# A fused attention and feed-forward kernel on eight cores: key blocks moved ahead of other loads, one rounding and three products moved earlier

## The chip, the cores and the metric

The kernel runs on the 8 cores of one Trainium2 chip, four on each of its two dies. Every core runs the same program on its own share of the queries. Each core has TensorE (PE, matmuls), VectorE (DVE), ScalarE (ACT), GpSimd (POOL) and SyncE (SP), which here only issues DMA transfers, and 16 DMA engines. The metric is the device time in microseconds of the slowest core.

## What is computed

One transformer block on x of 2048 tokens x 512 features, batch 1, in float32:

```python
x = layernorm(x + attention(x, w_q, w_k, w_v, w_o))          # 16 heads of 32, rotary, causal, ternary weights
x = layernorm(x + ffn(x, w_gate, w_up, w_down, scales))      # int8 weights, 512 -> 2048 -> 512

# attention, each weight w replaced by its ternary form:
scale = clip(mean(|w| in groups of 128), 1e-8)
w     = scale * (+1 if w/scale > .5, -1 if w/scale < -.5, else 0)
q, k, v = heads(x @ w_q.T), heads(x @ w_k.T), heads(x @ w_v.T);  q, k = rope(q), rope(k)
y     = softmax(causal(q @ k.T * 32 ** -0.5)) @ v
out   = y @ w_o.T
# ffn:
out   = ((silu(x @ w_gate * s_gate) * (x @ w_up * s_up)) @ w_down) * s_down
```

## The kernel before

Core c owns the 256 queries c, c+8, c+16, ... Precision is kept by splitting a float32 operand into a rounded high part and a low remainder (names in `_hi`, `_lo`) and adding the products of the parts.

A first program (`project_program`, up to about 156 us) computes ternary weights, values, and rotated keys and queries of all tokens, and stores the keys to DRAM (`parts`) as 4 head groups x 4 blocks of 512 tokens, 768 KB each.

The second program (`attention_and_ffn_program`) is the one that is changed. Its engines run instruction lists written out by hand, tied by semaphores; the order of the code of an engine is its order on the chip.

- **Attention.** There are G = 4 head groups and NJ = 16 key tiles of 128 tokens in each, so NE = 64 steps, numbered e = 16 g + i. `LAST` is 48, the first step of the last group. Step e is: scores on TensorE (L938, with the mask, L943) into one of three pairs of PSUM banks; the exponential on ScalarE (L1162) into one of PR = 4 buffers (`at_probs`); the product with the values on TensorE (L968); and on VectorE the addition into `at_acc` (L1227), from which the softmax's denominators come (`sums`, L978). Tiles narrow with i, from 256 queries to 16. TensorE does scores two steps ahead of values. The exponential of step e waits for the addition and the values of step e-4.
- **After a group** VectorE inverts the sums (L1243) and writes y (`divide`, L1251). ScalarE rounds it to `y_hi` (`high`, L1126; its tile is called q_hi in the rows) and GpSimd takes the remainder `y_lo` (`low`, L883; q_lo in the rows). In between, at set steps, W_o is made ternary. The last group is split: queries 0-127 (`first`) are complete after step 55, queries 128-255 (`second`) after step 63.
- **Key blocks.** Block s = 4 g + b is needed from step 4 s. Six buffers hold them: xt_hi, xt_lo (each two halves), wk_hi, wk_lo. SyncE issues the load of block s (`load_keys`, L108) once the scores of the block that held the buffer are done. Block 8 goes to wk_hi, 9 to wk_lo, 10 to xt_hi, 11 to xt_lo, 12 to xt_hi, 13 to xt_lo, 14 to wk_hi and 15 to wk_lo. Blocks 6 to 15 are issued in this program.
- **Other loads** on the same queue: four quarters of the feed-forward weights (`w_i8`, 768 KB each, L856), the core's own x (`x_res`, 512 KB), the scales (`s_gu`, 16 KB) and s_down (`s_dn`, 256 KB). They all count on one semaphore, `io_loaded`. ScalarE waits for all seven before its first cast of feed-forward weights (`cast_early(0)`, L1142), which stands behind the exponential of step 57; TensorE waits for all seven before it adds x_res.
- **W_o and the norm.** When attention is over, TensorE runs `out_products(n, k)` (L1012), three products for region n of the output and head group k. Region 0 is queries 0-127, regions 1 and 2 are the two halves of the columns of queries 128-255. `sums` of the second half of queries stands between the products of group 0 and group 1. x_res is added (L1018); VectorE takes statistics (L1286) and normalises (L1299); x1 is transposed (L1024, `turn`) for the feed-forward part.
- **Feed-forward**: 16 chunks of 128 hidden features: gate and up products (L1057), silu and multiplications, down products (L1070); then the second norm and the store.

## Time and profile before

| | |
|---|---|
| three runs, median (lowest to highest) | 297.97 us (297.72 to 301.44) |
| the profiled execution | 298.8 us |
| its span on the slowest core (core 0) | 296.8 us; the eight cores 291.7 to 296.8 us |
| busy share of the span, core 0 | PE 90%, DVE 72%, ACT 46%, POOL 39% |

The execution's time is that of the slowest core and is 2.0 us longer than that core's span. In the page's 40 slices (7.4 us each) TensorE is at nine tenths or more from slice 3 on nearly throughout, and the DMA row reads 9 from about 133 us to 215 us, and next to nothing behind that. The rows of the trace used below give a start, a duration, and in brackets how long the engine had been idle before and who released it. Rows in which several instructions are merged name the form of the first.

### The profile page before, as it was taken

What the parts mean: (1) busy time and instruction counts of PE and PEld (TensorE: products, weight loads), DVE (VectorE), ACT (ScalarE), POOL (GpSimd) and SP (SyncE); (2) the same over time, 40 slices, a digit from 0 to 9 for tenths busy, and PEclk for the clock granted to TensorE, in tenths of its full rate; (3) what the DMA queues carried; (4) which work ended last, traced back from release to release, by engine and by line L of the source; (5) the groups of instructions that cost most, each with busy time, mean ns of one, the idle gap of its engine ahead of it and who ended that gap; (6) DMA issues with size and microseconds to landing.
All of it is one profiled execution on the core that took longest, in us unless ns stands there. A gap on an engine that the chain in (4) does not pass through costs nothing. (4 is left out here: it accounts for less than half of the span.)

```text
span 296.8 us, 5390 instructions; the slowest of 8 cores (291.7 to 296.8 us)
## 1 busy us (share of the span) xinstructions
PE 268.2 (90%) x2025; PEld 208.7 (70%) x2025; DVE 214.8 (72%) x336; ACT 136.8 (46%) x231; POOL 115.1 (39%) x110
## 2 busy tenths in 40 slices
PE   0779999989899999999999999998999999999990
PEld 0257677878567777777777767766777778899970
DVE  0499478969999899995646999999699745531135
ACT  1786583157120221165357557575575437232320
POOL 2269377699550059656000232040221104342114
PEclk9999999999999999999999999999999999999996
DMA  5963914278499923579999999999950000000001
GB/s 63 316 223 70 221 66 116 97 285 261 81 385 212 226 103 117 212 183 255 301 214 214 212 214 218 225 236 202 235 141 2 0 2 0 2 1 0 2 0 71
DMA packets 15001, 44.41 MB, mean 150 GB/s; under 512 B 1952, under 2 KB 2464, under 8 KB 13216
## 3 DMA queue, kind: packets, MB, share of 16 engines
q1 hardware_dynamic: 14976, 44.07, 58.6%
q8 instruction: 16, 0.26, 0.4%
q14 instruction: 9, 0.07, 0.1%
HBM read 29.38 MB, written 14.68 MB: 148 GB/s over the span
## 5 line engine op out<-in xcount | busy, mean ns | idle before, releaser
L1227 DVE TENSOR_TENSOR at_acc<-at_probs,at_acc 128x960 f32<-128x960 f32 (+14 forms) x60 | 49.0, 817 | 4.9 <-DVE at_acc L1227 0.5
L1162 ACT ACTIVATE at_probs<-ps 128x1024 f32<-128x1024 f32 (+7 forms) x64 | 38.3, 625 | 26.0 <-PE ps L943 14.2
L660 DVE TENSOR_TENSOR pj_run_max<-ps,pj_run_max 128x960 f32<-128x960 f32 (+14 forms) x60 | 39.8, 687 | 6.8 <-PE ps L448 6.2
L332 POOL TENSOR_TENSOR pj_rotated<-pj_rotated,pj_turned 128x512 f32<-128x512 f32 (+1 forms) x20 | 24.7, 1237 | 35.7 <-DVE pj_turned L648 35.6
L401 PE MATMUL ps<-wv_hi,xt_hi 128*128 128x512 f32 x64 | 29.9, 467 | 2.1 <-DVE wv_lo L617 2.1
L443 PE MATMUL ps<-pj_q_diag,pj_k_hi 128*128 128x256 f32 (+8 forms) x100 | 27.8, 345 | 2.1 <-DVE pj_run_max L656 1.2
L401 PE MATMUL ps<-xt_hi,wk_hi 128*128 128x512 f32 x64 | 28.2, 441 | 0.8 <-issue 0.8
L539 ACT ACTIVATE pj_k_hi<-pj_rotated 128x512 fp32r<-128x512 f32 x16 | 10.1, 633 | 39.0 <-POOL pj_rotated L332 39.0
L1367 DVE SCALAR_TENSOR_TENSOR v_all<-ps,s_gu,v_all 128x256 f32<-128x256 f32 x15 | 7.3, 484 | 27.4 <-PE ps L1057 25.8
L912 POOL TENSOR_TENSOR wv_lo<-v_all,wv_lo 128x256 fp32r<-128x256 f32 x15 | 14.3, 951 | 32.1 <-ACT wv_lo L1211 32.1
L401 PE MATMUL ps<-wv_lo,xt_hi 128*128 128x512 f32 x64 | 25.1, 393 | 0.0
L401 PE MATMUL ps<-xt_hi,wk_lo 128*128 128x512 f32 x64 | 25.1, 393 | 0.0
L401 PE MATMUL ps<-wv_hi,xt_lo 128*128 128x512 f32 x64 | 25.1, 392 | 0.0
L401 PE MATMUL ps<-xt_lo,wk_hi 128*128 128x512 f32 x64 | 25.0, 391 | 0.0
L316 POOL TENSOR_TENSOR v_all<-v_all,pj_run_max 128x512 f32<-128x512 f32 x12 | 16.7, 1393 | 20.6 <-DVE v_all L611 20.6
L443 PEld LDWEIGHTS ps<-pj_q_diag,pj_k_hi 128*128 128x128 f32 x100 | 18.4, 188 | 8.1 <-DVE pj_run_max L660 3.0
L968 PE MATMUL ps<-at_probs,v_all 128*32 128x256 f32 (+15 forms) x512 | 22.3, 286 | 0.6 <-issue 0.6
L873 POOL TENSOR_TENSOR at_w_abs<-at_w_abs,at_w_sign 128x512 f32<-128x512 f32 x4 | 5.6, 1397 | 43.0 <-DVE at_w_abs L1234 43.0
L386 PE MATMUL ps<-v_all,mean_of 128*128 128x512 f32 x24 | 13.7, 674 | 9.4 <-ACT v_all L503 9.4
L527 ACT ACTIVATE v_all<-ps 128x512 f32<-128x512 f32 x16 | 9.3, 590 | 26.8 <-PE ps L401 26.7
L346 POOL TENSOR_TENSOR pj_k_lo<-pj_rotated,pj_k_hi 128x512 fp32r<-128x512 f32 x16 | 21.1, 1325 | 0.0
L401 PEld LDWEIGHTS ps<-wv_hi,xt_hi 128*128 128x128 f32 x64 | 12.1, 189 | 6.2 <-DVE wv_lo L617 4.0
(165 smaller groups left out, 610.2 us busy)
## 6 DMA issues: line engine op xcount, KB each, us to landing
parts<-pj_k_hi SPq DMA_DIRECT2D x32, 256.0 KB, 6.2
parts<-pj_k_lo SPq DMA_DIRECT2D x16, 256.0 KB, 6.6
xt_hi<-parts SPq DMA_DIRECT2D x5, 768.0 KB, 13.1
xt_lo<-parts SPq DMA_DIRECT2D x5, 768.0 KB, 16.0
v_all<-w_t SPq DMA_DIRECT2D x12, 256.0 KB, 7.9
x_raw<-x_t SPq DMA_DIRECT2D x6, 512.0 KB, 7.1
w_i<-w_ffn SPq DMA_DIRECT2D x4, 768.0 KB, 17.9
wk_lo<-parts SPq DMA_DIRECT2D x3, 768.0 KB, 19.4
```

Of the source, the lines that this page charges most:

```text
L316: nc.gpsimd.tensor_tensor(w_abs[:, n % 4, :], w_abs[:, n % 4, :], w_sign[:, n % 4, :], ALU.mult).then_inc(quant_done, 1)
L332: nc.gpsimd.tensor_tensor(rotated[:, u % 3, 0:w], rotated[:, u % 3, 0:w], turned[:, u % 2, 0:w], ALU.add).then_inc(rope_done, 1)
L346: nc.gpsimd.tensor_tensor(to, rotated[:, u % 3, 0:w], hi.bitcast(F32), ALU.subtract).then_inc(split_lo, 1)
L386: nc.tensor.matmul(ps[:, 4 + n % 4, :], mean_of[:], w_abs[:, n % 4, :], start=True, stop=True).then_inc(mean_ready, 1)
L401: last = nc.tensor.matmul(to, lhs, rhs, start=(k == 0 and n == 0), stop=(k == KC - 1 and n == 2))
L443: nc.tensor.matmul(to, keys, q_diag[:, n * heads:(n + 1) * heads, g, TQ - made:], start=True, stop=False)
L539: nc.scalar.activation(k_hi[:, (b % 2) * G + g, :], rotated[:, u % 3, :], ACT.Copy).then_inc(split_hi, 1)
L660: nc.vector.tensor_tensor(there, here, there, ALU.max).then_inc(max_taken, 1)
L912: nc.gpsimd.tensor_tensor(fuse_lo[:, o % 2, :], fuse[:, o % 2, :], fuse_hi[:, o % 2, :].bitcast(F32), ALU.subtract).then_inc(fuse_lo_done, 1)
L968: last = nc.tensor.matmul(ps_y[rows, to, 0, seen(e)], v_all[:, j, g * P + h * HD:g * P + (h + 1) * HD], probs[:, e % PR, h, seen(e)], star ...
L1162: nc.scalar.activation(to, here[:, :, :, seen(e)], ACT.Exp, scale=SCALE).then_inc(exp_done, 1)
L1227: nc.vector.tensor_tensor(a, p, a, ALU.add).then_inc(added, 1)
```

## The change

Three pieces of code move; no instruction is added or removed, and nothing computed differs.

1. SyncE's loads follow a written list, `LOADS`. Blocks 8 and 9 change places, blocks 10, 11 and 12 go ahead of the third quarter of the feed-forward weights and block 13 ahead of the fourth, and x_res, s_gu and s_dn go behind the last key block.
2. For the third head group (g = 2) ScalarE's `high` moves from behind the exponential of step 62 to behind that of step 60, and GpSimd's `low` from behind step 63 to behind step 61 in its loop.
3. TensorE's `out_products(0, 1)` moves ahead of the wait and the `sums` of the second half of queries.

```diff
--- before.py
+++ after.py
@@ -730,6 +730,12 @@
 SG = 3
 
 
+
+LOADS = [("keys", 6), ("ffn", 0), ("keys", 7), ("ffn", 1), ("keys", 9), ("keys", 8), ("keys", 10), ("keys", 11),
+         ("keys", 12), ("ffn", 2), ("keys", 13), ("ffn", 3), ("keys", 14), ("keys", 15)]
+assert sorted(n for what, n in LOADS if what == "keys") == list(range(NS, G * NB))
+
+
 def attention_and_ffn_program(nc, out, parts, scales, s_down, w_ffn, x_own, v_all, tail_rows, mask, ident16, ones, mean_of,
                               k_slots, q_stack, wo_hi, wo_lo, y_hi, y_lo, w_i8, x_res, s_gu, s_dn, w_raw, ident, ps_all,
                               k_loaded, q_loaded, wo_loaded, io_loaded):
@@ -846,19 +852,17 @@
         with nc.Block() as block:
             @block.sync
             def _(sp):
-                for s in range(NS, G * NB):
-
-                    was = max(t for t in range(s) if slot_of(t) == slot_of(s))
-                    sp.wait_ge(scores_ready, NJ * (was // NB) + LAST_USE[was % NB] + 1)
-                    load_keys(sp, s, parts, k_slots, k_loaded)
-                    n = s - NS
-                    if n < w_ffn.shape[0]:
+                for what, n in LOADS:
+                    if what == "keys":
+
+                        was = max(t for t in range(n) if slot_of(t) == slot_of(n))
+                        sp.wait_ge(scores_ready, NJ * (was // NB) + LAST_USE[was % NB] + 1)
+                        load_keys(sp, n, parts, k_slots, k_loaded)
+                    else:
                         sp.dma_start(w_i8[:, n], w_ffn[n]).then_inc(io_loaded, 16)
-                    elif n == w_ffn.shape[0]:
-                        sp.dma_start(x_res[:], x_own).then_inc(io_loaded, 16)
-                    elif n == w_ffn.shape[0] + 1:
-                        sp.dma_start(s_gu[:], scales).then_inc(io_loaded, 16)
-                        sp.dma_start(s_dn[:], s_down.unsqueeze(0).to_broadcast([P, C])).then_inc(io_loaded, 16)
+                sp.dma_start(x_res[:], x_own).then_inc(io_loaded, 16)
+                sp.dma_start(s_gu[:], scales).then_inc(io_loaded, 16)
+                sp.dma_start(s_dn[:], s_down.unsqueeze(0).to_broadcast([P, C])).then_inc(io_loaded, 16)
                 for t in range(QT):
                     sp.wait_ge(result_done, t + 1)
                     sp.dma_start(out[t], result[:, t, :]).then_inc(stored, 16)
@@ -901,7 +905,7 @@
                     if e in LOW_AT:
                         low_weights(LOW_AT[e])
                     g, i = divmod(e, NJ)
-                    if g and i == 15:
+                    if g and i == (13 if e >= LAST else 15):
                         low(g - 1)
                 low_of_first()
                 for t in range(QT):
@@ -1078,9 +1082,9 @@
                 pe.wait_ge(w_lo_done, KC)
                 pe.wait_ge(y_lo_done, G - 1)
                 out_products(0, 0)
+                out_products(0, 1)
                 pe.wait_ge(halves_added, 1)
                 sums(G - 1, (G - 1) % 2, second, NE)
-                out_products(0, 1)
                 out_products(0, 2)
                 pe.wait_ge(io_loaded, 16 * (w_ffn.shape[0] + 3))
                 residual(0)
@@ -1171,7 +1175,7 @@
 
                         act.wait_ge(sums_ready, G - 1)
                         nc.scalar.activation(moved[:], ps_y[:, (G - 2) % 2], ACT.Copy).then_inc(moved_out, 1)
-                    if g and i == (14 if e >= LAST else 15):
+                    if g and i == (12 if e >= LAST else 15):
                         high(g - 1)
                     if e in CAST_AT:
                         cast_early(CAST_AT[e])
```

**SyncE**, from the load that follows block 7 and the second quarter of the weights. Before (L108 are key blocks, L856 feed-forward weights; three key blocks follow):

```order
L108 DMA wk_hi<-parts 96x2048
L856 DMA w_i<-w_ffn 128x1536
L108 DMA wk_lo<-parts 96x2048
L856 DMA w_i<-w_ffn 128x1536
L108 DMA xt_hi<-parts 96x2048
L858 DMA x_res<-x_own 128x1024
L108 DMA xt_lo<-parts 96x2048
L860 DMA s_gu<-scales 128x32
L861 DMA s_dn<-s_down 128x512
L108 DMA xt_hi<-parts 96x2048
L108 DMA xt_lo<-parts 96x2048
```

With the change (L862 are the feed-forward weights), behind the load of block 9, which now comes first:

```order
L108 DMA wk_hi<-parts 96x2048
L108 DMA xt_hi<-parts 96x2048
L108 DMA xt_lo<-parts 96x2048
L108 DMA xt_hi<-parts 96x2048
L862 DMA w_i<-w_ffn 128x1536
L108 DMA xt_lo<-parts 96x2048
L862 DMA w_i<-w_ffn 128x1536
L108 DMA wk_hi<-parts 96x2048
L108 DMA wk_lo<-parts 96x2048
L863 DMA x_res<-x_own 128x1024
L864 DMA s_gu<-scales 128x32
L865 DMA s_dn<-s_down 128x512
```

Two of the four weight loads and the three small loads now stand behind key blocks that they stood ahead of.

**ScalarE**, from the exponential of step 60 (64 queries) on. Before:

```order
L1162 ACTIVATE at_probs<-ps 128x4x64
L1162 ACTIVATE at_probs<-ps 128x4x48
L1142 ACTIVATE xt_hi<-w_i 128x1024
L1162 ACTIVATE at_probs<-ps 128x4x32
L1126 ACTIVATE q_hi<-at_y 128x256
L1162 ACTIVATE at_probs<-ps 128x4x16
L1133 ACTIVATE q_hi<-at_y 128x128 x2
```

With the change:

```order
L1166 ACTIVATE at_probs<-ps 128x4x64
L1130 ACTIVATE q_hi<-at_y 128x256
L1166 ACTIVATE at_probs<-ps 128x4x48
L1146 ACTIVATE xt_hi<-w_i 128x1024
L1166 ACTIVATE at_probs<-ps 128x4x32
L1166 ACTIVATE at_probs<-ps 128x4x16
L1137 ACTIVATE q_hi<-at_y 128x128 x2
```

The rounding of the third group's y (q_hi<-at_y, 256 queries) now stands ahead of the exponentials of steps 61 to 63 and of one cast (xt_hi<-w_i).

**TensorE**, from the last values to the addition of x_res in region 0. Before:

```order
L968 MATMUL ps<-at_probs,v_all 32x16 x4
L1012 MATMUL ps<-wv_hi,q_hi 128x512
L1012 MATMUL ps<-wv_hi,q_lo 128x512
L1012 MATMUL ps<-wv_lo,q_hi 128x512
L978 MATMUL ps<-at_acc,ones 32x128 x4
L1012 MATMUL ps<-wv_hi,q_hi 128x512
L1012 MATMUL ps<-wv_hi,q_lo 128x512
L1012 MATMUL ps<-wv_lo,q_hi 128x512
L1012 MATMUL ps<-wv_hi,q_hi 128x512
L1012 MATMUL ps<-wv_hi,q_lo 128x512
L1012 MATMUL ps<-wv_lo,q_hi 128x512
L1018 MATMUL ps<-x_res,ident 128x512
```

With the change:

```order
L972 MATMUL ps<-at_probs,v_all 32x16 x4
L1016 MATMUL ps<-wv_hi,q_hi 128x512
L1016 MATMUL ps<-wv_hi,q_lo 128x512
L1016 MATMUL ps<-wv_lo,q_hi 128x512
L1016 MATMUL ps<-wv_hi,q_hi 128x512
L1016 MATMUL ps<-wv_hi,q_lo 128x512
L1016 MATMUL ps<-wv_lo,q_hi 128x512
L982 MATMUL ps<-at_acc,ones 32x128 x4
L1016 MATMUL ps<-wv_hi,q_hi 128x512
L1016 MATMUL ps<-wv_hi,q_lo 128x512
L1016 MATMUL ps<-wv_lo,q_hi 128x512
L1022 MATMUL ps<-x_res,ident 128x512
```

Six products instead of three now stand ahead of the sums (ps<-at_acc).

## Rows read from the trace of the kernel before

**Rows 1.** Cores: span of each and mean granted TensorE clock; three of the eight.

```profile
core 0: 296.8 us, clock 0.992
core 1: 296.7 us, clock 0.984
core 2: 292.3 us, clock 0.990
```

**Rows 2.** Windows, core 0, attention stage and first half of the tail.

```profile
156.00:244.00 88.00, 83.10 (x1023) 63.84 (x1023) 72.94 (x105) 53.18 (x93) 16.00 (x15) 1.00 0.74 160
```

**Rows 3.** Timeline, TensorE, core 0: start us, us, the instructions, [idle before <-releaser].

```profile
156.57 0.71 PE L938 MATMUL ps<-q_stack,xt_hi 100*128 100x256 f32 x4 [0.45 <-PEq L210]
...
191.85 0.74 PE L938 MATMUL ps<-q_stack,wk_hi 100*128 100x256 f32 x4
...
196.40 0.39 PE L968 MATMUL ps<-at_probs,v_all 128*32 128x240 f32 x2 [0.57 <-issue]
...
206.82 0.74 PE L938 MATMUL ps<-q_stack,xt_lo 100*128 100x256 f32 x4 [1.15 <-DMA xt_lo<-parts]
...
211.82 0.74 PE L938 MATMUL ps<-q_stack,xt_hi 100*128 100x256 f32 x4 [0.50 <-DMA xt_hi<-parts]
...
229.07 0.47 PE L1012 MATMUL ps<-wv_hi,q_hi 128*128 128x512 f32 x1 [0.52 <-POOL q_lo L883]
...
230.61 0.43 PE L978 MATMUL ps<-at_acc,ones 128*32 128x128 f32 x8 [0.62 <-DVE at_acc L1227]
...
231.77 0.39 PE L1012 MATMUL ps<-wv_hi,q_hi 128*128 128x512 f32 x1
...
232.46 1.02 PE L1018 MATMUL ps<-x_res,ident 128*128 128x512 f32 x2
```

**Rows 4.** Timeline, VectorE, core 0.

```profile
211.02 0.69 DVE L1232 SCALAR_TENSOR_TENSOR at_w_sign<-ps,at_w_sign 128x512 f32<-128x512 f32 x1 [2.03 <-PE ps L988]
...
226.18 0.41 DVE L1251 TENSOR_TENSOR at_y<-at_moved,at_inv 128x256 f32<-128x256 f32 x1
226.51 1.15 DVE L1227 TENSOR_TENSOR at_acc<-at_probs,at_acc 128x384 f32<-128x384 f32 x2
...
228.44 0.77 DVE L1227 TENSOR_TENSOR at_acc<-at_probs,at_acc 128x256 f32<-128x256 f32 x1
...
237.93 0.43 DVE L1286 BATCH_NORM_STATS2 at_stats<-ps 128x6 f32<-128x256 f32 x1 [0.79 <-PE ps L1012]
```

**Rows 5.** Timeline, TensorE, core 2: first scores, and sums of the last group.

```profile
154.20 0.71 PE L938 MATMUL ps<-q_stack,xt_hi 100*128 100x256 f32 x4 [0.45 <-PEq L210]
...
226.14 0.43 PE L978 MATMUL ps<-at_acc,ones 128*32 128x128 f32 x8 [0.60 <-DVE at_acc L1227]
```

**Rows 6.** Timeline, SyncE's DMA issues, core 0: key blocks 8 and 15.

```profile
173.55 0.30 SPq L108 DMA_DIRECT2D wk_hi<-parts  x1
...
201.04 0.30 SPq L108 DMA_DIRECT2D wk_lo<-parts  x1
```

**Rows 7.** DMA issues, core 0, of the same two: size, us from issue to landing.

```profile
wk_hi<-parts SPq DMA_DIRECT2D x1, 768.0 KB, 13.3
...
wk_lo<-parts SPq DMA_DIRECT2D x1, 768.0 KB, 20.5
```

**Rows 8.** Timeline, TensorE, core 1: sums of the last group.

```profile
228.88 0.53 PE L978 MATMUL ps<-at_acc,ones 128*32 128x128 f32 x8 [0.61 <-DVE at_acc L1227]
```

**Rows 9.** Windows, core 1: busy us, granted clock, DMA.

```profile
230.00:232.00 2.00, 2.00 (x6) 1.58 (x5) 1.52 (x4) 1.14 (x2) 0.00 (x0) 0.50 0.00 0
```

**Rows 10.** Timeline, ScalarE, core 0.

```profile
222.46 1.05 ACT L1142 ACTIVATE xt_hi<-w_i 128x1024 fp32r<-128x1024 int8 x1
...
226.38 0.33 ACT L1162 ACTIVATE at_probs<-ps 128x192 f32<-128x192 f32 x1 [0.47 <-DVE at_acc L1227]
...
227.71 0.42 ACT L1126 ACTIVATE q_hi<-at_y 128x256 fp32r<-128x256 f32 x1
```

**Rows 11.** Timeline, GpSimd, core 0.

```profile
228.20 0.72 POOL L883 TENSOR_TENSOR q_lo<-at_y,q_hi 128x256 fp32r<-128x256 f32 x1 [9.42 <-ACT q_hi L1126]
```

## The prediction

> **What bounds the kernel now.** I read the spans of the cores first, because the time is the slowest core's: core 0 (296.8) and core 1 (296.7) lead, core 2 is at 292.3 [rows 1]. Then core 0's windows: in the 88 us of attention and the start of the tail TensorE is busy 83.1 and VectorE 72.9 us, while the DMA engines work 0.74 of the time [rows 2]. TensorE has few holes, so I listed them in its timeline [rows 3]: 0.57 us at 196.40 that is put to nothing, 1.15 us until key block 11 lands (206.82), 0.50 for block 12 (211.82), 0.52 for the third group's y_lo (229.07) and 0.62 for VectorE's additions before the last sums (230.61). The timelines of the other cores show which of these are theirs too. Core 2 waits for no key. From its first scores to its last sums it takes 226.14 - 154.20 = 71.94 us [rows 5]; core 0 takes 230.61 - 156.57 = 74.04 [rows 3], 2.10 more. The chain of waits goes through VectorE just before the last sums and through TensorE behind them.
>
> Core 1 loses its time elsewhere. From its last sums (228.88, [rows 8]) to its end (296.7, [rows 1]) are 67.8 us; on core 2 they are 292.3 - 226.14 = 66.16. In 230 to 232 core 1's granted clock is 0.50 [rows 9], which is 1.2 GHz instead of 2.4. So that drop costs 1.66 us, and it comes right behind the same two holes, the last one 0.61 us [rows 8].
>
> **The key loads.** The loads stand in one queue that is full. The wait at 206.82 is block 11 landing. In the new order the two last weight quarters and x_res (768, 768 and 512 KB) no longer stand ahead of it. A wait of 1.15 us is gone if the block comes that much earlier, and 2 MB of a queue that moves 160 GB/s averaged over 88 us [rows 2] are over 10 us, so it goes with room, and block 12 likewise. What replaces it? Block 8 now stands behind block 9. It was issued at 173.55 [rows 6] and took 13.3 us [rows 7], so it landed at 186.85; TensorE wants it at 191.85 [rows 3]. One more block of 768 KB costs 4.9 us at that average, and less in a window in which the queue is full, as the average takes in 23 idle us: over the busy 0.74 it is 3.6 us. It lands at 190.5, 1.4 us in time. Block 9 is issued earlier and is needed four steps later.
>
> What is the wait worth? VectorE, which sets the pace, idled 2.03 us at 211.02 for a product that TensorE made late [rows 4]. TensorE's lateness there is the hole at 196.40 and the wait at 206.82. Lower bound of the gain on core 0: the key wait alone, 1.15. Upper bound: core 0 becomes core 2, 2.10. I take 1.15, because the hole at 196.40 is no key wait and nothing in the change removes it. The 0.50 at 211.82 I cost at nothing, since VectorE was still behind there. On the other cores, none of which waits for keys in its own timeline, this part is worth 0.
>
> **x_res and the scales last.** All seven io loads now end with the queue. The queue's end was block 15's landing, 201.04 + 20.5 = 221.5 [rows 6, 7]; the bytes are the same, so now s_dn lands then. ScalarE asks for it behind the exponential of step 57, at 222.46 before [rows 10], at 221.3 with 1.15 us gained. It may wait 0.2 us. Its next exponential has some 1.4 us before TensorE needs it (an estimate from the two score steps in between, 0.7 us each as at 191.85 [rows 3]), so this costs 0.
>
> **The rounding two steps sooner.** VectorE writes that y from 226.18 to 226.59 [rows 4]. ScalarE now comes to it behind step 60 and waits until 226.65, where before it began the exponential of step 61 at 226.38 [rows 10]. So steps 61 to 63 end 0.3 to 0.6 us later. VectorE's additions for them come after 228.44 [rows 4], so it does not notice, but the last value products do, and TensorE is free for W_o at about 228.9 instead of waiting until 229.07. The wait for y_lo thus turns into one for ScalarE and brings only 0.1 to 0.2 us, which counts for nothing, since the sums behind it wait for VectorE anyway.
>
> It moves GpSimd's subtraction too, and this I do count. Before, it ran 228.20 to 228.92 [rows 11], and VectorE's addition of step 60, issued at 228.44, took 0.77 us, though the two larger ones before it took 1.15 together [rows 4]. Now ScalarE is done at 226.65 + 0.42 = 227.07, and GpSimd starts at 227.14. The addition of step 59 has then just begun (second half of 226.51 to 227.66); GpSimd runs behind it, beside the reciprocal, and is done before step 60's addition. That takes 0.35 us off VectorE's chain to the last sums. Bounds: 0.4 gained, or 0.3 lost if GpSimd comes first and holds up step 59's addition. The Trainium skill (SBUF — State Buffer, Who interferes with whom) has the rule for this: an addition with both inputs in SBUF and a GpSimd instruction that reads SBUF exclude each other, and the first to start keeps the port for its whole length. The trace agrees with the exclusion, at 228.44; which comes first it cannot show.
>
> **Three products ahead of the sums.** Three products of 512 columns take 232.46 - 231.77 = 0.69 us [rows 3]. They now fall into the wait for VectorE: from 228.9, six take 1.4 us, to 230.3, and the sums would start at 230.61 - 0.35 = 230.26. What is behind the sums comes 0.69 earlier. It is on the path: VectorE waits 0.79 us for TensorE's last W_o products at 237.93 [rows 4], and 0.69 fits into that. Tail in all: 0.69 + 0.35 = 1.04 us on every core (bounds 0.4 and 1.1).
>
> **The clock.** The two holes ahead of core 1's drop, 0.5 and 0.6 us, shrink to about 0.1 to 0.3 each. I take it that the drop goes (1.66 us on core 1). Lower bound 0. The skill (TensorE: Matmul & The Clock Gate, Why this matters for your kernels) speaks against this: only idle time much longer than these holes should bring the clock down. By that rule the holes are not the cause and the drop stays, which is rival A.
>
> **The sum.** Core 0: 296.8 - 1.15 - 1.04 = 294.6. Core 1: 296.7 - 1.66 - 1.04 = 294.0. The slowest core is 294.6, 2.2 less, and the profiled execution of 298.8 becomes 296.6. That execution stood 0.3% over the median of 297.97, so for the median I say 297.97 - 2.2 = **295.8 us**.
>
> **Rivals.**
> - A. The clock drop stays, or comes on another of the slow cores. Core 1 ends at 296.7 - 1.04 = 295.7 and sets the time: gain 1.1, so 296.9. For it: core 0 had the same two holes and no drop, so they alone don't decide. Against: on core 1 they stand right ahead of it.
> - B. Core 0's hole at 196.40 goes too, as part of the crowding of the DMA engines. Core 0 ends at 293.7, core 1 at 294.0: gain 2.8, so 295.2. For it: core 2, which waits for no key, has no time lost there, as its 71.94 us say [rows 5].
> - C. Little change: GpSimd comes first and takes 0.3 off the tail's 0.69, and in most executions another core than 0 is slowest, which gains 0.4 alone: 297.6.
> - D. Slower. ScalarE stands at cast_early until s_dn, the last of the queue, lands, with the exponentials of steps 58 to 63 queued behind. It decides when s_dn lands later than 221.3 + 1.4 = 222.7; each us beyond is a us on that core. To lose the 2.2 gained and 1 us more it must land at about 225.9, 4.4 us later than block 15 did: 299.0. For it: s_gu and s_dn are many small pieces, and block 15 had nothing behind it. Against: the bytes are the same, and a faster queue than core 0's, as on the other cores, has more room.
>
> **Numbers.** Forecast 0.40, A 0.22, B 0.12, C 0.14, D 0.08, and 0.04 for something else, of either sign. The range reaches from B with half a us of scatter, 294.6, to just over C, 298.0, and leaves out D and half of the rest. About 2%, 6 us, is what a measurement of this kernel can tell from no change; no case but the unnamed ones comes near, hence faster 0.02, same 0.96, slower 0.02.
>
> **What would show it.** No wait for xt_lo or xt_hi on core 0's TensorE between 190 and 220, and VectorE's wait before w_sign of the last weight rows down from 2.03 to about 0.9. Block 8 landing at 190 to 191. cast_early(0) starting at 221 to 222. q_hi<-at_y starting within 0.1 us of the end of VectorE's write of y. Step 60's addition at 0.42 instead of 0.77. Six products ahead of the last sums, with a wait under 0.3 us before them. From last sums to the end 65.5 us on every core instead of 66.2 (67.8 with the drop). The prediction is wrong if core 0 waits at block 8, if ScalarE waits over 1.5 us for io_loaded, or if the clock still falls around 228 to 232 on a slow core.

## The result and the profile after

| | before | changed |
|---|---|---|
| median, us (lowest to highest), executions in alternation | 300.86 (297.72 to 307.58), 11 | 296.38 (295.11 to 296.98), 11 |
| ratio changed / before, 95% interval | | 0.989 (0.986 to 0.993) |
| profiled execution, its slowest core's span | 298.8, 296.8 (core 0) | 296.98, 295.0 (core 4) |
| spans of the eight cores | 291.7 to 296.8 | 291.7 to 295.0 |

The ratios leave out executions over 1.5% above their kernel's fastest, and the counts of cores below leave out four (310.0, 317.78, 318.15 and 323.99 us) in which two or four cores of one die ran at mean clocks of 0.82 to 0.95. In the later series of the kernel before, which have the span of every core, the long executions are, but for 310.0, ones in which one to three single cores lost time (see the base, below). If that holds for the three long ones here, whose spans are not recorded, the ratio understates the change, and the medians show it more fully. By the ratio the changed kernel is 1.1% faster, which is clear of no change but under 2%. The executions of the kernel before spread over 10 us, those of the changed one over 2. Of the 88 spans of single cores in the 11 changed executions none is above 297.5 us.

Two measures are used from here on, for each core: A is the time from the first scores of attention to the last `sums`, B from there to the core's end. All lines behind the written list have numbers four higher than before: L942 is the scores, L982 the sums, L1231 VectorE's addition, L1166 the exponential, L1130 `high`, L887 `low`.

The spans of the cores (span, mean granted TensorE clock) say which core sets the time:

```profile
core 0: 292.0 us, clock 0.994
core 1: 293.8 us, clock 0.990
...
core 4: 295.0 us, clock 0.992
```

Core 4 sets it only because it starts attention last. Its timeline of TensorE (start, us, instructions, idle before and releaser) has the first scores at 157.43, where core 0 has them at 154.47:

```profile
157.43 0.71 PE L942 MATMUL ps<-q_stack,xt_hi 100*128 100x256 f32 x4 [0.45 <-PEq L210]
...
227.18 0.42 PE L972 MATMUL ps<-at_probs,v_all 128*32 128x32 f32 x16 [0.34 <-ACT at_probs L1166]
227.53 0.50 PE L1016 MATMUL ps<-wv_hi,q_hi 128*128 128x512 f32 x1
...
228.81 0.39 PE L1016 MATMUL ps<-wv_lo,q_hi 128*128 128x512 f32 x1
229.50 0.42 PE L982 MATMUL ps<-at_acc,ones 128*32 128x128 f32 x8 [0.31 <-DVE at_acc L1231]
```

So A is 229.50 - 157.43 = 72.07, against 74.04 on core 0 before [rows 3] and 71.94 on core 2 [rows 5]. It is 72.04 to 72.08 on all eight cores. B is 295.0 - 229.50 = 65.50, and 65.46 to 65.60 on all eight; it was 66.2, or 67.8 where the clock dropped (cores 1, 5 and 7 of that execution). The two holes of TensorE are now 0.34 and 0.31 us, where they were 0.52 and 0.62 [rows 3], and the first waits for ScalarE's exponential instead of GpSimd.

Core 0, where the kernel before waited for keys, is busy without a gap from 190 to 212 us (columns: stretch, length, busy us of PE, weight loads, DVE, ACT and POOL with their counts, granted clock, DMA share, GB/s):

```profile
190.00:212.00 22.00, 22.00 (x305) 17.13 (x305) 20.18 (x28) 15.42 (x26) 5.35 (x5) 1.00 0.70 199
```

Before, the same stretch held 0.57 without a name, 1.15 for block 11 and 0.50 for block 12 [rows 3]. VectorE's wait for the weight product, 2.03 us [rows 4], is gone too: its row has no bracket, so no idle time is shown ahead of it.

```profile
206.80 0.69 DVE L1236 SCALAR_TENSOR_TENSOR at_w_sign<-ps,at_w_sign 128x512 f32<-128x512 f32 x1
```

Core 2 of the kernel before, which waited for no key, has the same instruction without a wait as well:

```profile
206.54 0.69 DVE L1232 SCALAR_TENSOR_TENSOR at_w_sign<-ps,at_w_sign 128x512 f32<-128x512 f32 x1
```

One thing became worse. The chain that ends last on core 0 (start, us, what) shows the addition of step 59 at 1.03 us:

```profile
222.29 0.56 DVE at_acc L1231
222.90 0.04 issue
222.95 1.03 DVE at_acc L1231
...
224.77 0.35 DVE at_acc L1231
```

and the timelines of ScalarE and GpSimd say what stood beside it:

```profile
222.41 0.42 ACT L1130 ACTIVATE q_hi<-at_y 128x256 fp32r<-128x256 f32 x1 [0.87 <-DVE at_y L1255]
...
222.90 0.73 POOL L887 TENSOR_TENSOR q_lo<-at_y,q_hi 128x256 fp32r<-128x256 f32 x1 [9.54 <-ACT q_hi L1130]
```

GpSimd began at 222.90, VectorE's addition 0.04 us later. Step 60's addition is down from 0.77 [rows 4] to 0.35, as was forecast, but step 59's, of 320 columns, takes 0.5 us longer and pays more than that back.

### The profile page after: what moved, and what is told of

Same layout as the page of the kernel before. It is cut to its first block and busy times, and to the rows that moved or that the text cites. A ratio compares the mean times of both kernels' runs of the same rounds, so it can differ in the third digit from the quotient of the medians.

```text
span 295.0 us, 5390 instructions; the slowest of 8 cores (291.7 to 295.0 us)
## 1 busy us (share of the span) xinstructions
PE 268.8 (91%) x2025; PEld 209.0 (71%) x2025; DVE 214.7 (73%) x336; ACT 137.1 (46%) x231; POOL 114.5 (39%) x110
## 5 line engine op out<-in xcount | busy, mean ns | idle before, releaser
L1231 DVE TENSOR_TENSOR at_acc<-at_probs,at_acc 128x960 f32<-128x960 f32 (+14 forms) x60 | 49.1, 819 | 4.9 <-DVE at_acc L1231 0.5
L1166 ACT ACTIVATE at_probs<-ps 128x1024 f32<-128x1024 f32 (+7 forms) x64 | 38.5, 624 | 23.0 <-DVE at_acc L1231 12.4
L386 PE MATMUL ps<-v_all,mean_of 128*128 128x512 f32 x24 | 14.6, 717 | 10.0 <-ACT v_all L503 10.0
```

The lines of the kernel that those rows point to most:

```text
L386: nc.tensor.matmul(ps[:, 4 + n % 4, :], mean_of[:], w_abs[:, n % 4, :], start=True, stop=True).then_inc(mean_ready, 1)
L1166: nc.scalar.activation(to, here[:, :, :, seen(e)], ACT.Exp, scale=SCALE).then_inc(exp_done, 1)
L1231: nc.vector.tensor_tensor(a, p, a, ALU.add).then_inc(added, 1)
```

## The experiments

The experiments were built on this theory: three separate gains (key waits, 0.69 us of products, a clock drop caused by the pair of holes) and one loss (GpSimd against VectorE). The rivals: the clock drops for another reason, the rounding pays, the new place of s_dn costs.

### One part at a time

**The loads alone.** The kernel before with the list `LOADS` and the SyncE loop of the change.

> The kernel before with the new order of loads alone; rounding and products as before. Read on each core: A, from the first scores to the last sums (71.94 us on an undisturbed core before, 74.04 on core 0, which waited for keys), and B, from the last sums to the core's end (66.16; 67.8 with a clock drop). Theory (the loads take away key waits and nothing else): A 71.9 to 72.0 on every core, B 66.2, holes of 0.52 and 0.61 us still ahead of and behind the first W_o products; against the kernel before 0.3 to 2 us faster in the median, since only executions with a full queue gain. Rival 1 (the loads bring nothing that lasts, the gain is the clock's and the tail's): same time as before. Rival 2 (the small loads at the end hold ScalarE): A over 72.5 on a core with a full queue. On the clock: if the two holes bring it down, some cores show a mean clock of 0.984 and B of 67.8 here, at the rate of before (3 of 8 in its profile).

Measured: 298.36 us (297.56 to 299.12, 12 executions), the kernel before beside it 300.84 (297.24 to 310.0, 23), ratio 0.998 (0.995 to 1.002). A is 71.90 to 71.93 on all eight cores; the two holes stand on all of them; B is 66.15 to 66.36 on five and 67.75 to 67.84 on cores 0, 1 and 7. Core 0's TensorE and its windows:

```profile
226.91 0.47 PE L1016 MATMUL ps<-wv_hi,q_hi 128*128 128x512 f32 x1 [0.53 <-POOL q_lo L887]
...
228.45 0.43 PE L982 MATMUL ps<-at_acc,ones 128*32 128x128 f32 x8 [0.60 <-DVE at_acc L1231]
...
229.20 0.63 PE L1016 MATMUL ps<-wv_hi,q_lo 128*128 128x512 f32 x1
```

```profile
222.00:229.00 7.00, 5.70 (x92) 4.32 (x93) 6.30 (x15) 2.99 (x8) 1.28 (x2) 1.00 0.01 2
229.00:236.00 7.00, 7.00 (x31) 5.50 (x31) 4.22 (x8) 3.69 (x5) 0.55 (x1) 0.76 0.00 0
```

A product of 512 columns takes 0.63 us instead of 0.40 behind 229.1, on an engine that is busy throughout. So the list takes away the key waits and nothing else, and evens A out over the cores. By the ratio it is not clear of no change; what it gains, 2.5 us between the medians, lies in the long executions of the kernel before.

**Loads and products, without the rounding.** The change with

```diff
-                    if g and i == (13 if e >= LAST else 15):
+                    if g and i == 15:
                         low(g - 1)
...
-                    if g and i == (12 if e >= LAST else 15):
+                    if g and i == (14 if e >= LAST else 15):
                         high(g - 1)
```

> The changed kernel with the rounding of the third group's y put back to its old place: new loads and the three products ahead of the last sums. Theory (the sooner rounding cost something, since GpSimd's subtraction starts 0.04 us ahead of VectorE's addition of step 59 and holds it up): A 71.94, B 65.46, sum 137.40, 0.13 us less than with the whole change (137.53), so the same or faster by 0.1 us; step 60's addition at 0.77 again, step 59's at 0.49. Rival (the rounding was needed to start the six products in time): A 72.2 or more, because TensorE reaches the sums after VectorE. On the clock: one hole of 0.5 us is left ahead of the products and under 0.1 ahead of the sums; if the pair of holes brings the clock down, fewer drops than in the run with the loads alone; if the holes are not the cause, as many.

Measured: 296.65 us (295.64 to 299.4, 12), ratio 0.994 (0.991 to 0.998), 1.7 less than the loads alone in the same series of alternating executions. B accounts for 0.7 of that. A is 71.92 to 71.96 and B 65.43 to 65.54, so A + B is 137.4, against 137.55 with the whole change: the rounding costs 0.13 us. The hole before the W_o products is 0.53 as before, that before the sums is gone. Core 4 is the exception, with A at 72.39. Its ScalarE and TensorE:

```profile
222.97 1.06 ACT L1146 ACTIVATE xt_hi<-w_i 128x1024 fp32r<-128x1024 int8 x1 [1.96 <-DMA s_dn<-s_down]
```

```profile
224.46 0.74 PE L942 MATMUL ps<-q_stack,wk_lo 100*128 100x256 f32 x4 [0.49 <-ACT at_probs L1166]
```

ScalarE stood 1.96 us for s_dn, 0.49 of it reached TensorE. That is the mechanism of rival D. The time that ScalarE can stand before TensorE waits, its cover, is 1.47 us here (1.96 - 0.49).

**The rounding alone.** The kernel before with the new places of `high` and `low` only (the two `if` lines above, the other way round).

> The kernel before with the sooner rounding alone. Theory: A is 72.07 on a core that waits for no key (0.13 more than 71.94), B 66.16: slightly slower than before. Step 59's addition takes about 1.0 us instead of 0.49, step 60's 0.35 instead of 0.77. Rival (the rounding saves the wait for y_lo of 0.52 us, as the hole before the W_o products suggests): A 71.4 to 71.8.

Measured: 298.87, one execution. The holes are 0.34 (ScalarE's exponential) and 1.00 (VectorE), A 72.03 to 72.05 on the seven cores without a key wait, B 66.2, or 67.7 to 67.8 on cores 1, 3 and 5. The rounding gives nothing by itself: TensorE comes to the sums earlier and waits there longer. TensorE of core 5, where the clock fell:

```profile
227.12 0.63 PE L984 MATMUL ps<-at_acc,ones 128*32 128x128 f32 x8 [0.99 <-DVE at_acc L1233]
```

**The products alone.**

```diff
                 out_products(0, 0)
+                out_products(0, 1)
                 pe.wait_ge(halves_added, 1)
                 sums(G - 1, (G - 1) % 2, second, NE)
-                out_products(0, 1)
```

> The kernel before with three W_o products ahead of the last sums alone. Theory: A 71.94 to 72.0 (the six products from 0.52 us of waiting for y_lo on end just before VectorE is ready) and B 65.46, 0.70 less than before. Rival (the products delay the sums by their own length, so that B's gain is paid for in A): A 72.3 to 72.6.

Measured: 299.63, one execution. B is 65.46 to 65.52 on all cores, with no drop in the tail, though the 0.53 hole is still there. A is 71.92 to 71.96 on six cores, though core 7 of them waits 0.31 for a key block, and 72.63 and 76.18 on cores 2 and 4, which wait 0.83 and 1.40. Core 4's TensorE, and its windows before and behind:

```profile
205.80 0.74 PE L944 MATMUL ps<-q_stack,xt_lo 100*128 100x256 f32 x4 [1.40 <-DMA xt_lo<-parts]
```

```profile
198.00:205.00 7.00, 6.40 (x96) 4.91 (x84) 6.48 (x9) 4.36 (x9) 0.00 (x0) 1.00 1.03 226
206.00:212.00 6.00, 6.00 (x42) 4.30 (x41) 2.12 (x5) 1.52 (x5) 0.00 (x0) 0.56 1.04 228
```

A key wait of 1.40 us was followed by a granted clock of 0.56 over the next 6 us, near its level of 1.2 GHz, and A became 4.2 us longer. So a key wait can cost three times its own length, the fall of the clock behind it included. This the profile before did not show: core 0's waits there drew no drop.

### The clock

Over the profiles so far, the clock fell right behind the start of the last sums on 9 of 24 cores of the kernels before, loads alone and rounding alone, and on 0 of 24 of the change, loads and products, and products alone. The nine have 1.1 to 1.4 us of idle time of TensorE there: holes of 0.53 and 0.60, or 0.34 and 1.00 with the rounding alone. The other three kernels have 0.5 to 0.7. On all nine cores the granted clock came down within 0.8 us of the start of the sums, behind it. The products could still do this in another way than by the holes. So the next kernel leaves all parts of the work where the loads-only kernel has them, and puts products that nobody reads into the two holes:

```diff
                 pe.wait_ge(y_lo_done, G - 1)
...
+                pe.wait_ge(cast_by_act, len(CAST_AT))
+                idle_products(2)
                 out_products(0, 0)
                 pe.wait_ge(halves_added, 1)
                 sums(G - 1, (G - 1) % 2, second, NE)
```

(`idle_products(2)` is two products of 512 columns; two more stand behind `out_products(0, 0)`, ahead of the wait for the additions. They read `xt_hi`, so they wait for ScalarE's casts into it.)

> The kernel with the new loads alone, and two idle products (512 columns, results not used) in each of the two holes of TensorE, ahead of the first W_o products and ahead of the last sums. Nothing else moves, so the place where the holes are is told apart from what comes sooner. A core's mean clock of 0.9865 or less marks a core with a drop inside the kernel: 26 of 96 cores with the new loads alone, 3 of 96 with loads and products, 5 of 88 with the whole change. Theory (the pair of holes brings the clock down): at most 6 of 96 here, none in 224 to 232 us in the profile, and a median 0.7 to 1.5 us under that of the loads alone (298.36), though A and B of a core without a drop stay at 71.9 and 66.2 (A up to 0.2 more if the idle products reach past VectorE). Rival (the drop has another cause, and the change removed it by making the stretch behind the sums shorter): 20 to 30 of 96 as before.

Measured: median 296.54 us (296.17 to 323.99, 12 executions), the kernel before beside it 298.56 (296.22 to 308.12, 27), ratio 0.996 (0.992 to 1.000). Core 1's TensorE:

```profile
225.76 0.73 PE L1036 MATMUL ps<-xt_hi 128*128 128x512 f32 x2
...
227.06 0.62 PE L1036 MATMUL ps<-xt_hi 128*128 128x512 f32 x2
227.91 0.43 PE L982 MATMUL ps<-at_acc,ones 128*32 128x128 f32 x8 [0.23 <-DVE at_acc L1234]
```

B is 66.12 to 66.41, as long as before where the clock held, and no core of this profile has a drop behind the last sums. (Core 2's clock fell earlier, behind a longer wait; see below.) Over all executions, counting the cores whose mean granted clock was 0.9865 or less:

| kernel | cores at 0.9865 or less | slowest core among them |
|---|---|---|
| before, beside the loads alone | 50 of 176 | 18 of 22 executions |
| before, beside the filled kernel | 62 of 216 | 21 of 27 |
| loads alone | 26 of 96 | 8 of 12 |
| loads alone, holes filled | 5 of 88 | 2 of 11 |
| loads and products | 3 of 96 | 1 of 12 |
| the change | 5 of 88 | 0 of 11 |
| with own semaphore (below) | 5 of 96 | 0 of 12 |

The same useful work, with the holes filled, has low clocks as rarely as the changed kernel, while the kernel before has them as often in both series (28 and 29%). (Its other long execution, 304.84, has one core at 302.8 and 0.965; without a trace its cause is open.) So idle time in this stretch draws the drop, and filling it is enough to stop it. What that gains in time is not shown by this run: its median is 1.8 us under that of the loads alone, but the kernel before was 2.3 lower in this later series too.

Three cautions. Which core drops is chance, as all cores have the same holes. The mean clock takes in the whole kernel and is a rough mark: core 4 of this profile, at 0.980, lost it in its first 20 us (0.83 there), and core 1 of the rounding alone had the drop at a mean of 0.989. And no run fills one hole alone. The first hole at its full 0.53 did not do it on the 16 profiled cores of the two kernels that kept it without the second, and with the rounding alone the drops came although it had shrunk to 0.34. So what decides is the idle time right ahead of the sums, or the sum of both.

Core 2 of the same profile (span 297.6) shows rival D in full, ScalarE first, then TensorE:

```profile
222.21 1.06 ACT L1149 ACTIVATE xt_hi<-w_i 128x1024 fp32r<-128x1024 int8 x1 [2.73 <-DMA s_dn<-s_down]
```

```profile
223.70 0.74 PE L942 MATMUL ps<-q_stack,wk_lo 100*128 100x256 f32 x4 [1.26 <-ACT at_probs L1169]
...
224.87 1.23 PE L942 MATMUL ps<-q_stack,wk_lo 100*128 100x256 f32 x4
```

s_dn landed at 222.2, ScalarE had stood 2.73 us, TensorE 1.26; the cover is 1.47 us again (2.73 - 1.26). Behind it the scores went from 0.74 to 1.23 us, in 226 to 232 us the granted clock was 0.53, and A was 75.45, 3.5 too long.

### The wait for s_dn taken away

The whole change, with the feed-forward weights on a semaphore of their own:

```diff
-                        sp.dma_start(w_i8[:, n], w_ffn[n]).then_inc(io_loaded, 16)
+                        sp.dma_start(w_i8[:, n], w_ffn[n]).then_inc(ffn_loaded, 16)
...
-                    act.wait_ge(io_loaded, 16 * (w_ffn.shape[0] + 3))
+                    act.wait_ge(ffn_loaded, 16 * w_ffn.shape[0])
```

(ScalarE then waits for the other three behind its last step, TensorE where it did.)

> The whole change, and the four feed-forward weight loads count on a semaphore of their own, so that ScalarE's first cast waits for them alone and no longer for x_res and the scales, which come last. Theory (on a core with a full queue ScalarE now waits for s_dn, 1.96 us on core 4 of the run with loads and products, and A grows by 0.45): A stays at 72.07 on every core, no wait of ScalarE for a DMA, and the median 0 to 0.3 us under the whole change's 296.38. Rival (such waits are too rare to count): no difference that can be measured.

Measured, in the same series as the filled kernel: 296.09 us (295.51 to 296.91, 12), ratio 0.994 (0.991 to 0.996). A is 72.03 to 72.07, B 65.47 to 65.72, with no wait for a transfer on any core. Its median lies within the scatter of the change's own, so no gain is measured; what it takes away is the wait for the three small loads, which none of the change's own profiled cores had.

### The collision taken away

Loads and products, with the second cast of feed-forward weights two steps later, behind the rounding rather than ahead of it:

```diff
-CAST_AT = {LAST + 9: 0, LAST + 13: 1}
+CAST_AT = {LAST + 9: 0, LAST + 15: 1}
```

> Loads and products, with the rounding at its old place in the steps (behind step 62), and ScalarE's second cast of feed-forward weights moved from behind step 61 to behind step 63. So the rounding comes 0.4 us sooner than before and later than in the change. Theory (GpSimd's subtraction should run beside VectorE's reciprocal, neither with the addition of step 59 nor with that of step 60): GpSimd starts at 71.2 to 71.3 us from the first scores (before: 71.6, with the change: 68.4), both additions at their plain lengths (0.49 and 0.35), A 71.55 to 71.65, B 65.46, the sum about 0.4 us under loads and products (137.42) and 0.5 under the change (137.55). Rival (the reciprocal is held up by GpSimd as the additions are): A 71.9 or more.

Measured: 295.4, one execution; A 71.55 to 71.59, B 65.46 to 65.65. VectorE, core 0:

```profile
224.06 1.15 DVE L1231 TENSOR_TENSOR at_acc<-at_probs,at_acc 128x384 f32<-128x384 f32 x2
...
226.00 0.40 DVE L1231 TENSOR_TENSOR at_acc<-at_probs,at_acc 128x256 f32<-128x256 f32 x1
```

Steps 58 and 59 take 1.15 together and step 60 0.40, where it was 0.77 [rows 4]. GpSimd began at 225.39 and ran to 226.12, almost wholly beside VectorE's reciprocal, which kept its 0.95 us. Both additions have nearly their plain length, and A is 0.37 shorter than with loads and products and 0.5 shorter than with the whole change. What `high` waited behind was the cast. (The start of GpSimd that was expected, 71.2 to 71.3 us from the first scores, had been read from core 0 with its key waits; it is 69.14 here against 69.53 with loads and products, so the move is the 0.4 us that was meant.)

**Both together**: this and the own semaphore, in the series of the filled kernel and the own semaphore.

> The two edits together: the second cast behind step 63, and the weight loads on their own semaphore, on top of loads and products. Theory: A 71.55 to 71.65 on every core and B 65.46, no waits for a DMA from the first scores on; median 295.9, 0.4 to 0.8 us under the whole change, a version faster than both kernels. Rival (the clock: with the wait for y_lo still there ahead of the products one hole is left, and it can bring drops back): as many drops as loads and products (3 of 96) or more, and no gain in the median.

Measured: 295.67 us (the median of ten executions; without 317.78 and 318.15 the other eight are at 294.83 to 296.27 with a median of 295.38), ratio 0.992 (0.989 to 0.995). A is 71.54 to 71.59, B 65.44 to 65.70. Its eight are 0.7 us under the change with its own semaphore in the same series, where A + B is 0.5 shorter. It is the best version that has more than one execution.

### More bytes in the queue

To widen what was rare, two extra loads of 512 KB go behind the third and fourth quarters of the weights, in three kernels: before, change, change with own semaphore. Nothing reads them before the end.

```diff
                         sp.dma_start(w_i8[:, n], w_ffn[n]).then_inc(io_loaded, 16)
+                        if n >= 2:
+                            sp.dma_start(extra[:, n - 2], w_ffn[n, :, 0:2]).then_inc(extra_loaded, 16)
```

> The kernel before with 1 MB more in the queue: behind the third and behind the fourth weight quarter 512 KB of it are loaded once more, into a buffer that nothing reads. On a full queue (215 GB/s) that is 4.9 us more ahead of key block 11. Theory (TensorE's key waits make the long executions of the kernel before): on cores whose queue is full A rises from 72 to 75 to 80, with waits for xt_lo and xt_hi and clock drops behind them; cores with a short queue stay at 71.9; the slowest core 300 or more. Rival (key waits are hidden behind VectorE, and the long executions have another cause): A under 74 everywhere.

> The changed kernel with the same 1 MB behind the same two weight quarters. Theory: no key waits over 0.5 us (only blocks 13 to 15 stand behind the extra bytes, and they had 5 us or more), but s_dn lands about 5 us later; on cores with a full queue it comes at 225 to 228, ScalarE waits for it at its first cast 3 to 7 us, and what is over 1.5 us of that goes into A (74 to 78). So the slowest core is slow too, by the other mechanism. Rival (the new order is safe against a full queue): A 72.1 everywhere.

> The changed kernel with the weight loads on their own semaphore, and the same 1 MB. Theory: the last weight quarter lands before about 215, ScalarE's cast does not wait, x_res and the scales are asked for only at 232: A 72.07 on every core, spans as without the extra bytes (289 to 295), so the rise in the two other runs is the two waits and nothing else. Rival (the extra bytes slow the cores by themselves, through HBM or the instruction fetches): A up on cores without any wait for a DMA.

Measured: before with more bytes, 297.27 and 307.21; the change, 295.33 and 302.74; with own semaphore, 298.87 as the median of eight (295.94 to 303.0), where the plain kernel before had 299.88 (296.41 to 305.5, 9), ratio to it 0.991 (0.983 to 0.999). In the profile of the first (307.21) core 4 waits 3.08 us for a key block at 203.76, its clock drops there and A is 80.75; core 2 waits 0.71 and 1.33 us and has 75.44; the others have 71.9 to 72.14. Cores 0, 1, 2 and 4 also show the drop behind the last sums, with B at 67.76 to 67.85. In that of the second (302.74) the late one is not s_dn, as I had expected, but key block 14, on core 7 alone:

```profile
222.65 1.22 PE L945 MATMUL ps<-q_stack,wk_hi 100*128 100x256 f32 x4 [5.89 <-DMA wk_hi<-parts]
```

A is 79.54 there. s_dn was late too, and ScalarE waited 2.27 us for it on core 1. TensorE of core 1:

```profile
223.00 0.74 PE L945 MATMUL ps<-q_stack,wk_lo 100*128 100x256 f32 x4 [0.80 <-ACT at_probs L1169]
...
227.67 0.43 PE L985 MATMUL ps<-at_acc,ones 128*32 128x128 f32 x8
```

The cover is 1.47 us once more, but A is only 72.12, 0.06 too long. In the changed kernel the two idle times behind, 0.34 and 0.31, took the rest up: both are gone on this core. With loads and products, where TensorE does not wait ahead of the sums, 0.49 had cost 0.45. So the expectation missed twice: with the queue overfull the keys themselves come late again, and the wait for s_dn that came cost next to nothing.

The third kernel's profile (296.31) has all cores at 72.05 to 72.09, as expected, but 4 of its 64 core spans over all executions exceed 297.5 us, up to 301.0, against 6 of 72 of the plain kernel before. Spans as without the extra bytes had been expected. Those executions have no trace, so whether it is a key block again stays open. In the two traced executions over 300 us the long cores are ones that waited for a key block, and the new order is not immune to that.

## Why the prediction was right or wrong

The forecast was 295.8 us for the median and 2.2 us of gain. The median came at 296.38, and the changed profiled execution at 296.98 against 296.6. That these are so near is in part luck: the base was 2.9 us too low and the gain 2.3 us too small between the medians. Measured against the kernel before, the gain is larger: 4.5 us between the medians, 3.2 by the ratio (0.0107 x 300). The later series with 27 executions of the kernel before has 2.5 between it and the change with own semaphore.

- **The base: wrong.** I took 297.97, the median of three. Eleven executions in alternation gave 300.86, 23 others 300.84, and 27 others 298.56. The kernel before loses up to 10 us in some executions, on one to three single cores with a mean clock of 0.95 to 0.98, and most of the chance of that is what the new list takes away: of 176 core spans of the kernel before beside the loads-only kernel 20 exceed 297.5, of that kernel's 96 none. The rows read from it held only the mild form, waits of 1.15 and 0.50. No long execution of the kernel before has a trace; that key waits make them long rests on this count and on the profiles of the products alone and of the kernel before with more bytes.
- **The key waits: mechanism right, term too small.** No key wait is left on any core, in the change or in the loads alone. Core 0's A went from 74.04 to that of its neighbours: 71.9 in the loads alone, 2.1 less, my upper bound, where I took 1.15. The step that failed is the pricing by TensorE's own wait. VectorE sets the pace, and its wait of 2.03 us [rows 4], which core 2 did not have, is the size of the loss. All of it went, where about 0.9 was expected to stay. The hole of 0.57 at 196.40 without a name was not seen on any core of the later profiles, those with the old list included. So rival B's outcome came in this one term; why the hole stood there is open.
- **Block 8.** Forecast to land at 190 to 191 on core 0 and to be wanted at 191.85. It landed at 178.9 on core 0 of the changed profile (issued 171.44, 7.5 us) and at 188.6 on core 4, the latest of the eight: no wait on any. The queue's speed differs by core and execution more than my sum allowed.
- **s_dn last: no cost in the profile, as forecast, but not at the time forecast, and not without risk.** On core 0, where it was to land at 221.5 with the queue's end, it landed at 206.3 (issued 199.06, 7.2 us). On core 4 it landed at 218.9 (issued 203.29, 15.6 us), ahead of the cast at 221.03. But cores of two other kernels with this list waited 1.96 and 2.73 us for it, at landings of 222.9 and 222.2, and one lost 3.5 us by it. Rival D's mechanism was right, and its cover of 1.4 us measured 1.47 three times (1.96 - 0.49, 2.73 - 1.26, 2.27 - 0.80). Its price of one us for each us beyond held in the first alone, where 0.49 cost 0.45. In the changed kernel with more bytes 0.80 cost 0.06, and with the holes filled 1.26 cost 3.5, a fall of the clock included. None of this shows in the change's median.
- **The rounding: right in that it brings next to nothing on TensorE.** The first hole went from 0.52 to 0.34 and waits for ScalarE. `high` started at 222.41 on core 0, right behind VectorE's write (221.96, 0.41 us).
- **GpSimd's subtraction: wrong.** I expected step 59's addition to be ahead by 0.1 us or less and to keep its speed, for 0.35 us gained. GpSimd came first by 0.04 us; the addition took 1.03 instead of 0.5 us. Step 60's then took 0.35, and the net is +0.13 on A, where the sum had 0.35 gained; that is inside my bound of 0.3 lost, as rival C had it. Kernels without the move have 71.9, without the collision at all 71.55. The Trainium skill (SBUF — State Buffer, Who interferes with whom) says that the first of the two to start keeps the port for its whole length; the rows agree: the addition began 0.04 us behind GpSimd (222.95 against 222.90) and ended at 223.98, 0.35 us behind GpSimd's end at 223.63. That is 0.15 less than its plain 0.5, so the two excluded each other nearly, though not quite, for the whole length. Where two starts lie within 0.1 us, rows like these do not settle which comes first, and so not the sign of the term.
- **The three products: right.** B went from 66.2 to 65.5, 0.70, where 0.69 was forecast, in every kernel that has them.
- **The clock: right, and shown.** B is 67.8 nowhere in the profile of the change. The five low mean clocks among its other executions have no trace. Two idle times of together 1.1 to 1.4 us, some 0.9 us of work apart, came ahead of drops on 9 of 24 cores, and filling them took low clocks from 26 of 96 core spans to 5 of 88. The Trainium skill (TensorE: Matmul & The Clock Gate, Why this matters for your kernels) asks for no idle gaps of a length several times that of these, to keep the clock up. In this kernel the shorter ones drew the drop: the measurement decides, and rival A, which followed the rule, fell.
- **The sum: the parts that missed partly cancelled in the profile.** Core 0 went from 296.8 to 292.0, of which 2.1 are the start of attention (156.57 to 154.47) and 2.7 are A and B, where 2.2 had been forecast: about 1 us more for the keys, 0.5 less for GpSimd. Core 4 now starts latest (157.43, the first is core 7 at 154.13) and sets 295.0. The start of attention, which lies behind the first program and is not touched by the change, thus makes 3.3 us between the first and the last core, and no term of mine had it.

## What to carry to other kernels

Read the waits for transfers as samples: in three profiles with the same order of loads, single cores waited from 0.3 to 1.4 us for the same blocks and the others not at all, and a drop of the clock may follow that costs more than the wait. Ask of each load how far its landing is ahead of its use on the worst core, put what is needed first at the head, and give a small load that is needed late a semaphore of its own. Short idle times of TensorE that do not lie on the path can be worth filling with work from behind them. Where a move brings two instructions of VectorE and GpSimd within a tenth of a microsecond of each other, move the blocker instead (here a cast), so that they are clear of each other.

## What the hardware showed that was not expected

- The granted clock fell behind two idle times of 0.53 and 0.60 us, though TensorE was busy for 5.70 of the 7 us ahead of it, and was 0.50 in 230 to 232 us of core 1 [rows 9], where TensorE worked without a pause. It was chance which core was met.
- A key wait of 1.40 us was followed by a clock of 0.56 over 6 us and a loss of 4.2 us in all.
- VectorE's addition of 320 columns went from about 0.5 to 1.03 us when GpSimd's subtraction began 0.04 us ahead of it. In the kernel before, that of 256 columns took 0.77 instead of 0.35, with GpSimd 0.24 us ahead (228.20 against 228.44) [rows 4, 11].
- The same load, block 8 in the profile of the change, takes 7.0 us from issue to landing on core 7, 7.5 on core 0, 14.2 on core 4 and 16.3 on core 2.
